# TensorE's edge steps in pairs, SyncE's hand-over of gathered chunks in twos and eights

### Which function is being tuned?

```python
h = relu(layernorm(x));  x = x + L0(h);  h = relu(layernorm(x));  x = x + L1(h)

def L0(emb):                                   # sums by dst, run twice
    for _ in range(2):
        x = segment_sum(x[src] * norm[:, None], dst, n); out = out + x
    return out / 3

def L1(x):                                     # sums by src
    h_all = einsum('ni,tio->tno', x, W)        # 16 edge types
    h = segment_sum(h_all[edge_type, dst] * (w / deg[src])[:, None], src, n)
    return layernorm(h) * gamma + beta + bias + x @ w_self
```

### What does the change do?

SyncE waits once for two landings (one semaphore now serves two neighbouring slots) and adds 2 to `landed`; it frees eight slots with one packed-word load, one wait for TensorE and one increment. TensorE works out the chunks of two steps, waits once for both one-hots and once for the later landing, and then issues both products. The 97 steps of pass 1 behind its 3,125th still go one at a time.

```diff
+    FREED = 8
+    PAIRS = SLOTS // 2
...
-                for n in range(CHUNKS + BEHIND):
-                    if n < CHUNKS:
-                        sp.wait_ge(rows_gathered[n % SLOTS], landings(p, n))
-                        sp.sem_inc(landed[p], 1)
+                to_free = CHUNKS - SLOTS
+                for n in range(1, CHUNKS + FREED + BEHIND, 2):
+                    n_last = min(n, CHUNKS - 1)
+                    if n - 1 < CHUNKS:
+                        sp.wait_ge(pair(n_last), landings(p, n_last))
+                        sp.sem_inc(landed[p], n_last - n + 2)
                     m = n - BEHIND
-                    if 0 <= m < CHUNKS - SLOTS:
-                        at = m
-                        if at % 4 == 0:
-                            word = sp.value_load(ends[p // 2][0:1, at // 4:at // 4 + 1], min_val=0,
-                                                 max_val=(1 << 28) - 1)
-                        blk = (word >> (7 * (at % 4))) % P if at % 4 else word % P
-                        sp.wait_ge(step_summed[p], blk + (first_step(p, m) + 1))
-                        sp.sem_inc(slot_free[p], 1)
+                    at = m // FREED * FREED
+                    if m >= 0 and m % FREED in (FREED - 2, FREED - 1) and at < to_free:
+                        end = min(at + FREED, to_free) - 1
+                        word = sp.value_load(ends[p // 2][0:1, end // 4:end // 4 + 1], min_val=0,
+                                             max_val=(1 << 28) - 1)
+                        blk = word >> 21 if end % 4 == 3 else (word >> (7 * (end % 4))) % P if end % 4 else word % P
+                        sp.wait_ge(step_summed[p], blk + (first_step(p, end) + 1))
+                        sp.sem_inc(slot_free[p], end - at + 1)
...
-            def step(p, s, word_at, landing, o, to, width):
+            def place(p, word_at, landing):
...
-                slot = (due + (-CREDIT - 1) % SLOTS) % SLOTS
-                pe.wait_ge(landed[p], due)
-                pe.wait_ge(onehot_ready[p], s + 1)
-                pe.matmul(to[:, 0:width], O[:, o, :], rings[:, bass.ds(slot * HW, width)],
-                          start=True, stop=True).then_inc(step_summed[p], 1)
+                return due, pe.snap((due + (-CREDIT - 1) % SLOTS) % SLOTS * HW)
+
+            def steps(p, s, word_at, landing, n, slots, to, width):
+
+                at = [place(p, word_at + k, landing + k) for k in range(n)]
+                pe.wait_ge(onehot_ready[p], s + n)
+                pe.wait_ge(landed[p], at[-1][0])
+                for k in range(n):
+                    pe.matmul(to((s + k) % slots)[:, 0:width], O[:, (s + k) % slots, :],
+                              rings[:, bass.ds(at[k][1], width)], start=True, stop=True).then_inc(step_summed[p], 1)
...
-                    step(p, s, s, s, s % LEAD, bank[s % LEAD], D)
+                    if s % 2 == 0:
+                        steps(p, s, s, s, min(2, last - s), LEAD, a_bank, D)
```

More of the change, by code:

```diff
@@ L322, in build @@
         res0_loaded = several("res0_loaded", AHEAD)
-        rows_gathered = several("rows_gathered", SLOTS)
+        pair_gathered = several("pair_gathered", PAIRS)
         landed, slot_free = several("landed", 3), several("slot_free", 3)
@@ L382, in group, with pair @@
             return len(pieces[g]), (GC if g < FULL else LC), (GS if g < FULL else LS), g * GC, g * GS
+        def pair(n):
+            return pair_gathered[n // 2 % PAIRS]
         def landings(p, n):
-            return 16 * (p * ((CHUNKS - n % SLOTS - 1) // SLOTS + 1) + n // SLOTS + 1)
+            last, odd = (CHUNKS - 1) // 2, CHUNKS % 2
+            k = n // 2 % PAIRS
+            per_pass = 2 * ((last - k) // PAIRS + 1) - (odd if last % PAIRS == k else 0)
+            return 16 * (p * per_pass + 2 * (n // 2 // PAIRS) + n % 2 + 1)
         def key_unit(u):
@@ L528, in _ @@
                     pool.indirect_dma_start(ring3[:, n % SLOTS, 0:D], None, tabs_d[p], rows_at(src_t[:, n:n + 1])) \
-                        .then_inc(rows_gathered[n % SLOTS], 16)
+                        .then_inc(pair(n), 16)
             pool.wait_ge(step_summed[1], STEPS)
@@ L665, in step, with a_bank @@
                 due = left + (landing + 1 - N_BLOCKS + CREDIT)
-                slot = (due + (-CREDIT - 1) % SLOTS) % SLOTS
-                pe.wait_ge(landed[p], due)
-                pe.wait_ge(onehot_ready[p], s + 1)
-                pe.matmul(to[:, 0:width], O[:, o, :], rings[:, bass.ds(slot * HW, width)],
-                          start=True, stop=True).then_inc(step_summed[p], 1)
+                return due, pe.snap((due + (-CREDIT - 1) % SLOTS) % SLOTS * HW)
[6 more added lines that the diff above has]
+                              rings[:, bass.ds(at[k][1], width)], start=True, stop=True).then_inc(step_summed[p], 1)
+            def a_bank(k):
+                return bank[k]
             word = [None]
@@ L678, in _ @@
             for p in range(2):
-                for s in range(STEPS if p == 0 else CHUNKS):
+                last = STEPS if p == 0 else CHUNKS
+                for s in range(last):
                     if s % P == 0 and p == 0:
                         pe.wait_ge(span_done, s // P + 1)
-                    step(p, s, s, s, s % LEAD, bank[s % LEAD], D)
+                    if s % 2 == 0:
+                        steps(p, s, s, s, min(2, last - s), LEAD, a_bank, D)
                     if p == 0 and s in first_move:
@@ L709, in edge_step @@
                     pe.wait_ge(y_added[1], s - 1 if i < LAG else s)
-                    step(1, s, s, s, s % LEAD, bank[6 + (i % 2 if i < LAG else 0)], D)
+                    steps(1, s, s, s, 1, LEAD, lambda k: bank[6 + (i % 2 if i < LAG else 0)], D)
             for i in range(LAG):
@@ L734, in _ @@
             for g in range(FULL + 1):
[L735 to L738, removed]
+                _, _, n_steps, base_n, _ = group(g)
+                for j in range(0, n_steps, 2):
+                    n = min(2, n_steps - j)
+                    steps(2, s, g * G_SPANS * P + j, base_n + j, n, UNROLL, a_bank, HW)
+                    s += n
         @block.scalar
```

### What does the profiler show before the change?

How to read it: one execution, slowest core, us unless ns; L and a number is a source line. 1 busy time by engine, 2 the same in 40 slices (tenths; PEclk the granted TensorE clock), 3 DMA queues, 4 the chain that set the end, 5 groups by cost and what they waited for, 6 DMA issues and landing times.

```text
span 14452.2 us, 189098 instructions
## 1 busy us (share of the span) xinstructions
PE 7509.3 (52%) x23193; PEld 5421.3 (38%) x23193; DVE 7347.9 (51%) x27401; ACT 1010.6 (7%) x2683; POOL 9039.9 (63%) x9524
## 2 busy tenths in 40 slices
PE   2445455555555455454555554585555555555555
PEld 1333333333333333333334433343333333333333
DVE  5555555555555555555544443454444444444446
ACT  1000011111111111111100000040000000000000
POOL 6666666666666566666666666516666666666664
PEclk9555555555555555555555555595555555555555
DMA  3111111111111211111111111271111111111111
GB/s 112 46 46 46 45 46 46 46 45 46 46 46 46 59 46 46 46 46 45 46 46 46 46 50 46 90 294 45 46 46 45 46 46 45 46 46 46 46 45 45
DMA packets 425649, 794.90 MB, mean 55 GB/s; under 512 B 155180, under 2 KB 257320, under 8 KB 411960
## 3 DMA queue, kind: packets, MB, share of 16 engines
q0 software_dynamic: 303136, 621.43, 15.0%
q10 hardware_dynamic: 46062, 118.83, 2.1%
q1 hardware_dynamic: 75306, 42.54, 1.1%
HBM read 647.32 MB, written 134.85 MB: 54 GB/s over the span
## 4 chain that ended last, share of the span: by engine, by line
issue 36%; SPq 31%; PE 23%; DVE 4%; another core or an unknown queue 4%; DVEq 1%; ACT 0%; DMA 0%; POOL 0%; ACTq 0%; POOLq 0%
PE bank L669 20%; SPq L452 10%; SPq L461 8%; SPq L460 8%; SPq L457 6%; PE bank L724 2%; DVE base L1289 1%; DVEq L1289 1%; DVE base L1371 1%; DVE O L1280 0%; PE bank L613 0%; DVE O L1360 0%; DVEq L1371 0%; DVEq L1269 0%
## 5 line engine op out<-in xcount | busy, mean ns | idle before, releaser
L669 PE MATMUL bank<-rings,O 128*128 x20496 | 6866.2, 473 | 6601.7 <-SPq L452 3278.0
L669 PEld LDWEIGHTS bank<-rings,O 128*128 128x128 f32 x20496 | 4957.0, 308 | 8487.4 <-issue 8430.6
L528 POOL DMA_INDIRECT rings<-gather_table,walk x6250 | 5925.4, 948 | 3386.1 <-SPq L461 1722.0
L1289 DVE TENSOR_TENSOR base<-base,bank 128x128 f32 x6444 | 1856.6, 288 | 4342.8 <-PE bank L669 2675.4
L542 POOL DMA_INDIRECT rings<-typed_rows,base x3125 | 2964.1, 949 | 1637.9 <-SPq L461 817.6
L1371 DVE TENSOR_TENSOR base<-base,bank 128x129 f32 x3804 | 1104.2, 290 | 2520.8 <-PE bank L669 1353.2
L1280 DVE TENSOR_SCALAR O<-iota_f,walk 128x128 f32<-128x128 f32 x6444 | 1908.0, 296 | 4.6
L1360 DVE TENSOR_SCALAR O<-iota_f,tabs 128x128 f32<-128x128 f32 x3804 | 1350.5, 355 | 3.1
L810 ACT COPY bank<-base 128x256 f32<-128x256 f32 (+1 forms) x921 | 333.8, 362 | 5695.7 <-issue 3007.9
L1146 DVE COPY_PREDICATED base<-bank,held 128x256 f32<-128x256 int32 (+1 forms) x921 | 459.1, 499 | 0.5 <-issue 0.5
L1143 DVE COPY_PREDICATED base<-bank,base 128x256 f32<-128x256 int32 (+1 forms) x921 | 459.2, 499 | 0.0
(11 more groups left out here) (186 smaller groups left out, 1672.1 us busy)
## 6 DMA issues: line engine op xcount, KB each, us to landing
rings<-gather_table,walk POOLq DMA_INDIRECT x6250
typed_rows<-work ACTq DMA_DIRECT2D x66, 1024.0 KB
rings<-typed_rows,base POOLq DMA_INDIRECT x3125
typed_rows<-base ACTq DMA_DIRECT2D x32, 1024.0 KB
gather_table<-work SPq DMA_DIRECT2D x28, 448.0 KB
residual<-work SPq DMA_DIRECT2D x14, 448.0 KB
residual<-walk ACTq DMA_DIRECT2D x14, 448.0 KB, 5.2
work<-in_x SPq DMA_DIRECT2D x13, 448.0 KB
```

The source lines that it names most:

```text
L528: pool.indirect_dma_start(ring3[:, n % SLOTS, 0:D], None, tabs_d[p], rows_at(src_t[:, n:n + 1])) \
L669: pe.matmul(to[:, 0:width], O[:, o, :], rings[:, bass.ds(slot * HW, width)], start=True, stop=True).then_inc(step_summed[p], 1)
L1289: dve.tensor_tensor(y, y, of[:, 0:D], ALU.add).then_inc(y_added[p], 1)
```

### What were the times without the change?

| what | value |
|---|---|
| time, median of 3 runs | 14452.37 us (14451.84 to 14457.42) |
| the profiled execution: its time / its span | 14454.15 us / 14452.2 us |
| busy: POOL, PE, DVE, ACT | 63%, 52%, 51%, 7% |
| granted TensorE clock, mean | 0.537 |
| chain that ended last, largest shares | issue 36%, SPq 31%, PE 23%, DVE 4% |
| of it by line | L669 (PE) 20%, L452 10%, L461 8%, L460 8%, L457 6% |

### What happened to the run time?

The edit cost 4.9% of the run time.

The changed kernel takes 15163.41 us (median of 8 runs, 15145.52 to 15176.97) against 14452.1 us of before in the same comparison: a ratio of 1.049, with a 95% interval of 1.0479 to 1.0502. It is 711 us slower.

The account below looks back on a forecast made before the run. With SyncE out of the path, GpSimd's gathers at 1.25 us were to bound the kernel: at most about 2210 us less would give 12240 us; 2000 us was taken, giving 12450 us, range 12270 to 13150 us.

Parts of the forecast that it names:

- SyncE holds the chunks up and should drop out of the path: Gather ring, all three passes: SyncE limits the chunks; with about a quarter of its instructions it stops being the limit.
- The next limit is GpSimd at 1.25 us from gather to gather, so up to 2210 us can go: GpSimd's gathers: of 5024 us idle before them 2812 us stay, so at most about 2210 us go; 2000 us taken.
- TensorE and VectorE keep up, at 1.9 us per pair: Products and sums with one-hots three steps ahead: estimated 1.9 us per pair against 2.5 us for two gathers.
- The strongest way to slower: joint waits make the two engines take turns at over 3.0 us per pair: TensorE and VectorE, passes 0 and 1: freeing in eights then stops GpSimd too, about 14700 us; any slower end 0.05.

Follow-up runs that it names:

- TensorE's pairs alone: The kernel before with only TensorE's steps issued in pairs; SyncE still hands on each landing and frees each slot by itself: 14434.19 us, 0.9991.
- SyncE's part alone: The changed kernel with TensorE's pairs undone, one step at a time with its own two waits; SyncE still frees eight slots at once: 15335.13 us, 1.0615.

### Why was the prediction wrong?

The forecast was 12450 us, faster with a chance of 0.93; measured were 15163.41 us, a ratio of 1.049 (1.0479 to 1.0502). **The main cause is that SyncE frees eight slots of the gather ring at once: with two at once, and all else of the change kept, the kernel takes 14344.04 us, 0.993 of the time before.** Freeing in eights lets GpSimd gather in unbroken runs of 14.7 instead of 6.1 on average, and well into such a run VectorE and SyncE see TensorE's products late: 1,188 of the 6,444 sums of passes 0 and 1 came over 0.5 us behind the product's end in the trace (or VectorE's arrival, if later), by 3.03 us on average. That the pace of the gathers matters was shown by making GpSimd slower: with 1.42 us instead of 1.25 us from gather to gather, still in eights, the ratio fell from 1.049 to 1.009. More sums were late then (1,911), but by 1.68 us on average.

- **"SyncE holds the chunks up and should drop out of the path."** Half right. SyncE's own work did shrink, from 35,035 to 10,630 instructions (30%, forecast was about a quarter), and it waits for TensorE instead, 1762.3 us of 3,000 us against 96.5 us before. But its slowness before was in part an effect: the same register operation of SyncE took 0.10 us at one time and 0.71 us at another (chain of waits of the kernel before, L460), the slow ones in the main inside runs of gathers:

```profile
3010.48 0.10 SPq L460
...
3014.89 0.71 SPq L460
...
3019.28 0.11 SPq L460
```

- **"The next limit is GpSimd at 1.25 us from gather to gather, so up to 2210 us can go."** This is the step that failed. The 1.25 us were read inside short runs, which SyncE's slow freeing broke off. In the changed kernel the sums are late in 1% of the time during the first four gathers of a run, and in 80 to 86% during the eleventh to sixteenth. So the ring could not be fed at 1.25 us for long without slowing those who empty it. No kernel tried had its passes near 1.25 us per gather; the best, with freeing in twos, needs 1.48 us in passes 0 and 1 (9250 us over 6,250 gathers), and before it was 1.49 us.
- **"TensorE and VectorE keep up, at 1.9 us per pair."** The term was right where nothing is late: pairs start 2.0 us apart. On average over passes 0 and 1 a pair took 3.14 us (10116 us over 3,222 pairs); the late sums alone are 1.12 us a pair (3599 us over 3,222).
- **"The strongest way to slower: joint waits make the two engines take turns at over 3.0 us per pair."** The rate came true, mostly by luck, as the reason was mostly another. TensorE's pairs alone gave 0.9991, so the joint wait costs nothing by itself. With SyncE's part alone and single steps, passes 0 and 1 lost 507 us; pairs added 302 us to that (10116 against 9814). While slots come free in eights, giving each product its own one-hot wait brought 340 us back in passes 0 and 1 and a ratio of 1.0325: a lead of three one-hots is too short to ride out late sums. In pass 2 the semaphore updates came late too (141 of 157 recorded during gathers 13 to 16 of a run), but with one-hots eight ahead pairs help there: 4543 us against 4946 us with single steps and the same SyncE.

What stays open: where in the chip the delay arises, and by what gathers cause it. The trace shows that the semaphore's updates are recorded late and that VectorE goes on right behind them (for 1,057 of the 1,188 late sums); the runs show that the gathers' pace and the portion in which slots come free change how late. It isn't shown whether the product ends late or its update arrives late, because the ends of products are modelled in these traces. The Trainium skill (Perfetto Trace Analysis, Per-instruction lifecycle) says that an instruction's waiting and the spreading of its semaphore update lie outside the recorded window; this trace agrees as to the waiting: VectorE's wait before one late sum shows as 3.02 us of idle time and not as a part of an instruction.

### What carries over to other kernels?

A rate read in short bursts is not a rate that can be held: before a freed producer is priced at its shortest interval, look in the trace at what its neighbours do at the end of its longest unbroken runs. A slow hand-back of buffers can be a useful brake, so batch the landing side and the freeing side separately and try the portion size (here twos 0.993, fours 0.998, eights 1.049). Room between two engines hides such delays where the first can run ahead: with one-hots eight ahead and steps in pairs pass 2 got no slower in spite of its late updates (4543 us against 4589 us before), with three ahead passes 0 and 1 lost 809 us. When a wait moves from one engine to another and the time doesn't fall, slow the freed engine on purpose: if the whole gets faster, it was probably disturbing the others; here the delays themselves, measured in the trace, said so too.

### What did the runs show of the hardware?

- Indirect gathers issued back to back at 1.25 us left the gathers themselves alone (median 0.944 us on GpSimd after and 0.947 us before, and by the trace's packets 2.13 us from issue to landing at any place in a run, in both kernels), but far into a run TensorE's products were seen late by VectorE and SyncE, by 5 us at the worst hundredth of the sums of passes 0 and 1. It ended with the gathers: in passes 0 and 1 of the changed kernel 83% of the first microsecond behind a run was spent in late sums, and at most 1% from the fourth on. An idle time of 1.2 us after each eighth gather did not end it.
- SyncE's single instructions took over 0.4 us (mostly 0.70 us) in 12% of cases at the first gather of a run and in 66% at the ninth and tenth, in the kernel before; between runs, 2 to 3 us after the last gather, in 1%.
- A scratch clear of 0.14 us behind each gather did not slow the gathers: GpSimd's 0.30 us between two gathers took it in, and the interval stayed 1.25 us. The kernel as a whole was 1.3 points slower with it (1.0622 against 1.049), for a reason that is not shown.
